# Embedding tower with pairwise interactions: the pair matmuls of a quarter in one batch, the gram sums behind it

## The chip, the cores and the metric

The kernel runs on one core of one Trainium2 chip. The metric is the device time of one execution in microseconds; lower is better.

## What is computed

For each of 1024 rows, 39 embedding vectors of 32 numbers are looked up, e[b, i, d]. Two layers of pairwise products follow, then a small dense tower. Cut to what matters:

```
conv1  = einsum("bid,bjd,ijk->bkd", e, e, W1)          # 39 x 39 pairs, k = 128
hidden1, final1 = conv1[:, :64], conv1[:, 64:]
conv2  = einsum("bid,bjd,ijk->bkd", e, hidden1, W2)     # 39 x 64 pairs, k = 128
z = sum over d of concat(final1, conv2)                 # 192 numbers a row
h = relu(concat(z, dense_ctx) @ W_top1 + b_top1)        # 512
h = relu(h @ W_top2 + b_top2)                           # 256
y = h @ W_top3
```

Only hidden1 is needed with d kept. For final1 and conv2 the sum over d can be taken first: the kernel forms, for each row b, the gram matrix of its 39 fields with the 64 hidden numbers and the 39 fields (103 x 39 sums over d), and multiplies that with the weights.

## The kernel before, in words

The batch is cut into 8 tiles of 128 rows and each tile into 4 quarters, 32 quarters in all (`end`). A quarter is 32 rows, 1024 columns (row, d), handled as two halves g of 512 columns.

**How one quarter passes through the engines.** POOL gathers the fields of a tile from HBM with one indirect transfer per field (L319, 39 a tile, fewer in the first two tiles) into a ring of five parts of 13 fields. DVE turns each part of the tile (`turn_fields`, L701) into `tok`, and ACT copies the fields twice beside themselves (`copy_fields`, L489) and into a block layout (`set_apart`, L501, `x_apart`). PE transposes the quarter into two PSUM banks, `fresh0` and `fresh1` (`transposes`, L349), and ACT copies them into `xt` (`keep_transposes`, L512). SP then builds four shifted copies of `xt`, the `arrays`, with eleven SBUF transfers (L298), and DVE multiplies arrays with each other: seven products k of two halves (`multiply`, L719). PE multiplies the products with the pair weights and accumulates over the seven k into the bank `acc` (`hidden`, L359; half g in PSUM partitions 0 to 63 or 64 to 127, each matmul of two instructions). ACT copies `acc` to `hidden_t` (`keep_hidden`, L519), PE turns it into `turned` (`turn_hidden`, L370), ACT copies that into `tok` beside the fields (`keep_turned`, L525). PE forms the gram matrices, one group of eight instructions per half (`gram_sums`, L384), ACT copies them into `m_sum` and `g_sum` (`keep_sums`, L540 and L545). Once per tile follow `layer2` (L395, L399), `tower1` (L409, L413), `tower2` (L421) and `tower3` (L428), in the quarters 1, 2, 3 and 0 of the next tiles.

**Buffers.** `xt`, `arrays`, `prod` and `x_apart` have two slots, one for even and one for odd quarters. In PSUM, `acc` has two banks (one per quarter in turn), `fresh` two, `turned` one, `misc` one, and `gram` two banks that hold one half's group at a time, so that the second group of a quarter waits until ACT has copied the first (`sums_kept`).

**What sets the order.** Each engine's program is written out by hand and runs in that order; semaphores join them. The order of PE in a quarter (L441 to L461) is: `hidden` for k = 0 to 3 (`FIRST = 4`), `layer2` in the quarters 4t+1, the first gram group of the quarter before, the transposes of quarter + 2, the tower step, `hidden` for k = 4 to 6, the second gram group of the quarter before, the turn of this quarter's hidden part. ACT's order (L596 to L622) is: `keep_turned` of the quarter before, late fields, `set_apart`, early fields, `keep_z`, the first half's sums, `keep_transposes` of quarter + 2, the tower's activations, `keep_hidden`, the second half's sums. In DVE's program the field transposes of the next tile stand ahead of the products of the next quarter (L754 to L766). The very last gram groups are drained by ACT and DVE together, and one of them goes into `acc` so that it needn't wait (L463, L767).

Of the kernel before, what the change touches and what calls it, by code (L numbers as in the profile page):

```python
# [42 lines left out]
FIRST = 4  # L43
# [72 lines left out]
def build(nc, ap, out):  # L116
# [9 lines left out]
    with ExitStack() as ctx:  # L126
# [61 lines left out]
        acc = ctx.enter_context(nc.psum_tensor("acc", [P, 2, 512], F32))  # L188
        fresh = [bank("fresh0"), bank("fresh1")]
        turned = bank("turned")  # L190
        misc = bank("misc")
        gram = ctx.enter_context(nc.psum_tensor("gram", [P, 2, 512], F32))
# [132 lines left out]
        def _(pe):  # L325
# [15 lines left out]
            def transposes(quarter):  # L341
                t, q = divmod(quarter, QUARTERS)
                pe.wait_ge(fields_copied, 2 * (t + 1))
                for g in range(2):
                    if quarter >= 1:

                        pe.wait_ge(xt_ready, 2 * (quarter - 1) + g + 1)
                    for u in range(QUAD):
                        last = nc.tensor.transpose(fresh[g][0:KX, u * P:(u + 1) * P],  # L349
                                                   tok[:, t % 2, q * STEP + g * QUAD + u, HALF:], cf("ident"))  # L350
                    last.then_inc(xtr_done, 1)

            def hidden(quarter, k):
                if k == 0 and quarter >= 2:
                    pe.wait_ge(hidden_ready, quarter - 1)
                rows = ROWS_OF[k]
                for g in range(2):
                    pe.wait_ge(prod_ready[k], 2 * quarter + g + 1)
                    last = nc.tensor.matmul(acc[g * HALF:(g + 1) * HALF, quarter % 2, :], w_pair[0:rows, k, :],  # L359
                                            prod[0:rows, quarter % 2, k, g * GT:(g + 1) * GT],  # L360
                                            start=(k == 0), stop=(k == NPROD - 1))
                if k == NPROD - 1:
                    last.then_inc(main_done, 1)

            def turn_hidden(quarter):
                pe.wait_ge(hidden_ready, quarter + 1)
                if quarter >= 1:
                    pe.wait_ge(hidden_turned, quarter)
                for u in range(QUAD):
                    last = nc.tensor.transpose(turned[:, u * P:(u + 1) * P], hidden_t[:, u * P:(u + 1) * P], cf("ident"))  # L370
                last.then_inc(htt_done, 1)

            def gram_sums(quarter, g, sums=gram):
                t, q = divmod(quarter, QUARTERS)
                pe.wait_ge(hidden_turned, quarter + 1)
                pe.wait_ge(apart_ready, quarter + 1)
                if quarter == 0 and g == 0:

                    pe.wait_ge(picked_ready, len(jobs))
                if sums is gram and (g == 1 or quarter >= 1):  # L380

                    pe.wait_ge(sums_kept[1 - g], quarter + g)
                for u in range(QUAD):
                    last = nc.tensor.matmul(sums[0:GR, u // 2, (u % 2) * QUAD * GI:(u % 2 + 1) * QUAD * GI],  # L384
                                            tok[:, t % 2, q * STEP + g * QUAD + u, 0:GR],
                                            x_apart[:, quarter % 2, g * QUAD + u, :], start=True, stop=True)
                last.then_inc(gram_done[g], 1)
# [53 lines left out]
            for quarter in range(end):  # L441
                t, q = divmod(quarter, QUARTERS)
                for k in range(FIRST):
# [3 lines left out]
                if quarter >= 1:  # L447
                    gram_sums(quarter - 1, 0)
                if quarter + 2 < end:
# [7 lines left out]
                for k in range(FIRST, NPROD):  # L457
                    hidden(quarter, k)
                if quarter >= 1:
                    gram_sums(quarter - 1, 1)  # L460
                turn_hidden(quarter)  # L461
            tower3(TILES - 2)
            gram_sums(end - 1, 0, acc)  # L463
            pe.wait_ge(last_kept, 1)
            gram_sums(end - 1, 1)
            pe.wait_ge(last_kept, 3)
# [6 lines left out]
        def _(act):  # L473
# [41 lines left out]
            def keep_hidden(quarter):  # L515
# [3 lines left out]
                nc.scalar.activation(hidden_t[:, :], acc[:, quarter % 2, :], copy).then_inc(hidden_ready, 1)  # L519
# [9 lines left out]
            def keep_sums(quarter, g, blocks=BLOCKS, of=gram):  # L529
# [6 lines left out]
                src = of[:, :, 0:2 * QUAD * GI].rearrange("p h (b i) -> p i h b", i=GI)  # L536
# [59 lines left out]
            for quarter in range(end):  # L596
# [3 lines left out]
                if quarter >= 1:  # L600
                    keep_turned(quarter - 1)
                if t + 1 < TILES and q == 2:
                    copy_fields(t + 1, CUT, GOES)
                set_apart(quarter)
                if t + 1 < TILES and q == 1:
                    copy_fields(t + 1, 0, CUT)
                if t >= 1 and q == 1:
                    keep_z(t - 1)
                if quarter >= 1:
                    keep_sums(quarter - 1, 0)  # L610
# [9 lines left out]
                keep_hidden(quarter)  # L620
                if 1 <= quarter < end - 1:
                    keep_sums(quarter - 1, 1)  # L622
            keep_turned(end - 1)
# [3 lines left out]
            keep_sums(end - 1, 0, [], acc)  # L627
# [8 lines left out]
        def _(dve):  # L636
# [130 lines left out]
            for quarter, g, of in ((end - 2, 1, gram), (end - 1, 0, acc), (end - 1, 1, gram)):  # L767
                dve.wait_ge(gram_done[g], quarter + 1)
                src = of[:, :, 0:2 * QUAD * GI].rearrange("p h (b i) -> p i h b", i=GI)
# [65 lines left out]
```

## Time and profile before

| what | value |
|---|---|
| median of 3 runs | 483.34 us (482.47 to 484.52) |
| profiled execution, its own time | 486.85 us |
| its span | 485.0 us |
| PE, PEld busy | 445.0 us (92%), 268.0 us |
| DVE, ACT, POOL busy | 335.2, 320.5, 296.1 us |
| mean granted TensorE clock | 0.968 |
| DMA, mean | 142 GB/s, 68.92 MB |

The span runs from the first to the last instruction; the time of the execution holds 1.85 us around it. Busy time of PE counts pipelined matmuls whose ends are modelled, so a busy PE has no gap but need not be at its peak. PEld, the weight loads, lies beside PE. SP issues the transfers of the arrays and does not count as busy. The time in a quarter is best read from the starts of its groups of instructions in the timeline.

### The profile page before, as it was taken

How to read it: one execution, taken by the hardware profiler on the slowest of the kernel's cores; microseconds unless marked ns; L12 is line 12 of the kernel's file. 1: busy time of each engine (PE TensorE's matmuls, PEld its weight loads, DVE VectorE, ACT ScalarE, POOL GpSimd, SP SyncE). 2: the span in 40 equal slices, each digit the busy share in tenths (PEclk: the TensorE clock that was granted, in tenths of full speed). 3: DMA queues.
4: the chain of work that ended last, by engine and by line, in shares of the span. 5: the costliest groups of instructions: out<-in, count | busy, mean ns of one | idle time of the engine just before them, and what ended most of it. 6: DMA issues, size and time to landing. Idle time of an engine off the chain costs nothing.

```text
span 485.0 us, 7912 instructions
## 1 busy us (share of the span) xinstructions
PE 445.0 (92%) x2664; PEld 268.0 (55%) x2664; DVE 335.2 (69%) x538; ACT 320.5 (66%) x805; POOL 296.1 (61%) x292
## 2 busy tenths in 40 slices
PE   3677497999999999999999999999999989999976
PEld 1345134454755475657554766565665645575565
DVE  4766489777948786788578867787778764872630
ACT  1104135887587869786987688777977667858722
POOL 5777777777777777777777777777777700000000
PEclk9958798999999999999999999999999999999989
DMA  5591666666566655666466636664666446644100
GB/s 149 159 308 44 169 168 149 166 170 162 127 158 170 163 136 141 170 169 156 113 172 162 176 89 168 167 169 113 169 165 175 105 118 156 161 122 107 40 1 1
DMA packets 33464, 68.92 MB, mean 142 GB/s; under 512 B 11080, under 2 KB 18720, under 8 KB 33296
## 3 DMA queue, kind: packets, MB, share of 16 engines
q1 hardware_dynamic: 23936, 63.61, 48.9%
q0 software_dynamic: 9216, 4.74, 6.1%
q8 instruction: 21, 0.34, 0.3%
q14 instruction: 19, 0.16, 0.1%
q10 hardware_dynamic: 272, 0.07, 0.1%
HBM read 12.15 MB, written 0.00 MB: 25 GB/s over the span
## 4 chain that ended last, share of the span: by engine, by line
POOL 42%; PE 16%; issue 15%; SPq 10%; DMA 8%; DVE 6%; ACT 3%; POOLq 0%; ACTq 0%; DVEq 0%
POOL x L319 42%; PE acc L359 7%; SPq L298 6%; DMA arrays<-xt 5%; DVE prod L719 4%; SPq L268 3%; PE gram L384 3%; PE misc L395 2%; DMA prod<-in_head_ids 2%; PE misc L421 1%; DMA x<-in_tbl,ids 1%; PE fresh L349 1%; DVE tok L701 1%; DVE prod L667 1%; DVE x L679 1%
## 5 line engine op out<-in xcount | busy, mean ns | idle before, releaser
L319 POOL DMA_INDIRECT x<-in_tbl,ids x288 | 295.9, 1028 | 91.1 <-issue 87.2
L359 PE MATMUL acc<-prod,w_pair 117*64 117x512 f32 (+1 forms) x896 | 214.2, 605 | 7.6 <-DVE prod L719 7.5
L719 DVE TENSOR_TENSOR prod<-xt,arrays 117x512 f32<-117x512 f32 (+1 forms) x256 | 166.7, 692 | 45.5 <-DMA arrays<-xt 45.3
L719 DVE TENSOR_TENSOR prod<-arrays 117x512 f32<-117x512 f32 x192 | 125.4, 694 | 58.3 <-DMA arrays<-xt 58.3
L359 PEld LDWEIGHTS acc<-prod,w_pair 117*64 117x64 f32 (+1 forms) x896 | 60.5, 137 | 115.1 <-issue 98.8
L384 PEld LDWEIGHTS gram<-x_apart,tok 128*103 128x103 f32 x504 | 66.6, 169 | 50.7 <-issue 50.7
L545 ACT ACTIVATE g_sum<-gram 32x192 f32<-32x192 f32 x305 | 87.1, 286 | 3.6
L384 PE MATMUL gram<-x_apart,tok 128*103 128x156 f32 x504 | 82.8, 308 | 4.6 <-ACT g_sum L545 3.5
L540 ACT ACTIVATE m_sum<-gram 64x320 f32<-64x320 f32 x126 | 53.4, 424 | 30.8 <-PE gram L384 29.8
L501 ACT ACTIVATE x_apart<-tok 32x312 f32<-32x312 f32 x128 | 59.5, 465 | 1.4
L512 ACT ACTIVATE xt<-fresh 117x512 f32<-117x512 f32 x64 | 35.0, 595 | 17.3 <-DVE prod L719 14.5
L489 ACT ACTIVATE tok<-tok 128x832 f32<-128x832 f32 (+1 forms) x32 | 21.9, 735 | 36.1 <-DVE tok L701 36.1
L395 PEld LDWEIGHTS misc<-m_sum,w_layer 128*128 128x128 f32 x320 | 37.7, 198 | 7.6 <-issue 5.7
L395 PE MATMUL misc<-m_sum,w_layer 128*128 128x128 f32 x320 | 39.2, 283 | 1.7 <-DVE g_sum L774 1.7
L349 PE MATMUL fresh<-const,tok 128*117 128x128 f32 x256 | 35.1, 283 | 4.8 <-ACT tok L489 4.8
L336 PE MATMUL gram<-prod 125*128 125x256 f32 x48 | 23.2, 629 | 15.7 <-DMA prod<-in_tbl 9.4
L349 PEld LDWEIGHTS fresh<-const,tok 128*117 128x117 f32 x256 | 32.3, 188 | 6.2 <-ACT tok L489 5.2
L519 ACT ACTIVATE hidden_t<-acc 128x512 f32<-128x512 f32 x32 | 19.1, 598 | 15.6 <-PE acc L359 15.2
L701 DVE STREAM_TRANSPOSE tok<-x 128x416 f32<-128x416 f32 x24 | 22.0, 961 | 8.2 <-DMA x<-in_tbl,ids 8.1
L336 PEld LDWEIGHTS gram<-prod 125*128 125x128 f32 x48 | 12.0, 291 | 26.5 <-DVE prod L655 19.3
L525 ACT ACTIVATE tok<-turned 128x512 f32<-128x512 f32 x32 | 19.3, 603 | 2.5 <-PE turned L370 1.8
L370 PE MATMUL turned<-const,hidden_t 128*128 128x128 f32 x128 | 19.9, 279 | 0.8 <-ACT hidden_t L519 0.7
(41 smaller groups left out, 194.9 us busy)
## 6 DMA issues: line engine op xcount, KB each, us to landing
arrays<-xt SPq DMA_DIRECT2D x352, 156.0 KB
x<-in_tbl,ids POOLq DMA_INDIRECT x288, 3.6
prod<-in_tbl SPq DMA_DIRECT2D x16, 125.0 KB
w_layer<-in_w_layer SPq DMA_DIRECT2D x1, 1280.0 KB, 14.3
prod<-in_head_ids SPq DMA_DIRECT2D x1, 768.0 KB, 9.6
prod<-in_head_ids SPq DMA_DIRECT2D x1, 512.0 KB, 9.7
w_top<-in_W_top SPq DMA_DIRECT2D x1, 512.0 KB, 10.5
w_final<-in_w_final SPq DMA_DIRECT2D x1, 384.0 KB, 6.4
```

The source lines that it names most:

```text
L298: sp.dma_start(arrays[row:row + rows, quarter % 2, a - 1, :], xt[field:field + rows, quarter % 2, :])\
L319: pool.indirect_dma_start(out=x[:, part % RING, i, :], out_offset=None, in_=ap[f"tbl_{f}"], in_offset=bass.IndirectOffsetOnAxis(ap=ids[:, ...
L336: last = nc.tensor.matmul(gram[:, at % 2, k * EACH * D:(k + 1) * EACH * D], one_hot[at % 2][0:rows, k * P:(k + 1) * P], tables[2 * i + k], ...
L349: last = nc.tensor.transpose(fresh[g][0:KX, u * P:(u + 1) * P], tok[:, t % 2, q * STEP + g * QUAD + u, HALF:], cf("ident"))
L359: last = nc.tensor.matmul(acc[g * HALF:(g + 1) * HALF, quarter % 2, :], w_pair[0:rows, k, :], prod[0:rows, quarter % 2, k, g * GT:(g + 1) ...
L384: last = nc.tensor.matmul(sums[0:GR, u // 2, (u % 2) * QUAD * GI:(u % 2 + 1) * QUAD * GI], tok[:, t % 2, q * STEP + g * QUAD + u, 0:GR], x ...
L395: nc.tensor.matmul(misc[:, 0:P], w_layer2[:, m, :], m_sum[:, m, :], start=(m == 0), stop=(m == HM - 1))
L501: last = nc.scalar.activation(x_apart[s * D:(s + 1) * D, quarter % 2, :, s * GI:(s + 1) * GI], tok[s * D:(s + 1) * D, t % 2, q * STEP:(q + ...
L512: nc.scalar.activation(xt[:, quarter % 2, g * GT:(g + 1) * GT], fresh[g][0:KX, :], copy)\
L540: last = nc.scalar.activation(to.rearrange("p m (h b) -> p m h b", h=2), src[0:HALF, half * HM:half * HM + fields, :, :], copy)
L545: last = nc.scalar.activation(to.rearrange("p m (h b) -> p m h b", h=2), src[HALF + row:HALF + row + rows, lo:hi, :, :], copy)
L719: nc.vector.tensor_tensor(prod[0:rows, quarter % 2, k, lo:hi], operands[0][:, lo:hi], operands[1][:, lo:hi], ALU.mult).then_inc(prod_ready ...
```

## The change

PE's order in a quarter becomes: all seven `hidden` k, `layer2` in the quarters 4t+1, both gram groups of the quarter before, the transposes of quarter + 2, the tower step, the turn. `acc` is one bank; the two halves' gram groups have two banks each (four in all); the turned hidden part goes into the bank `fresh[0]` of the transposes, so the turn waits until ACT has copied the first half of quarter + 2 out of it, and the transposes wait until ACT has copied the turned part. ACT's order becomes: `set_apart`, fields, `keep_hidden`, `keep_z`, `keep_transposes`, tower, `keep_turned`, both halves' sums of the quarter before. At the end four gram groups in place of three are drained by ACT and DVE together, and none goes into `acc`.

```diff
-FIRST = 4
...
-        acc = ctx.enter_context(nc.psum_tensor("acc", [P, 2, 512], F32))
+        acc = bank("acc")
         fresh = [bank("fresh0"), bank("fresh1")]
-        turned = bank("turned")
+        turned = fresh[0]
         misc = bank("misc")
-        gram = ctx.enter_context(nc.psum_tensor("gram", [P, 2, 512], F32))
+        gram = ctx.enter_context(nc.psum_tensor("gram", [P, 4, 512], F32))
...
                     if quarter >= 1:
                         pe.wait_ge(xt_ready, 2 * (quarter - 1) + g + 1)
+                        if quarter >= 3 and g == 0:
+                            pe.wait_ge(hidden_turned, quarter - 2)
...
             def hidden(quarter, k):
-                if k == 0 and quarter >= 2:
-                    pe.wait_ge(hidden_ready, quarter - 1)
+                if k == 0 and quarter >= 1:
+                    pe.wait_ge(hidden_ready, quarter)
...
             def turn_hidden(quarter):
                 pe.wait_ge(hidden_ready, quarter + 1)
+                pe.wait_ge(xt_ready, 2 * min(quarter + 2, end - 1) + 1)
...
-            def gram_sums(quarter, g, sums=gram):
+            def gram_sums(quarter, g):
...
-                if sums is gram and (g == 1 or quarter >= 1):
-                    pe.wait_ge(sums_kept[1 - g], quarter + g)
+                else:
+                    pe.wait_ge(sums_kept[g], quarter)
+                    if quarter == end - 1:
+                        pe.wait_ge(last_kept, g + 1)
...
             for quarter in range(end):
                 t, q = divmod(quarter, QUARTERS)
-                for k in range(FIRST):
+                for k in range(NPROD):
                     hidden(quarter, k)
                 if t >= 1 and q == 1:
                     layer2(t - 1)
                 if quarter >= 1:
                     gram_sums(quarter - 1, 0)
+                    gram_sums(quarter - 1, 1)
                 if quarter + 2 < end:
                     transposes(quarter + 2)
...
-                for k in range(FIRST, NPROD):
-                    hidden(quarter, k)
-                if quarter >= 1:
-                    gram_sums(quarter - 1, 1)
                 turn_hidden(quarter)
             tower3(TILES - 2)
-            gram_sums(end - 1, 0, acc)
-            pe.wait_ge(last_kept, 1)
+            gram_sums(end - 1, 0)
             gram_sums(end - 1, 1)
-            pe.wait_ge(last_kept, 3)
+            pe.wait_ge(last_kept, 4)
...
-                if quarter >= 1:
-                    keep_turned(quarter - 1)
-                if t + 1 < TILES and q == 2:
-                    copy_fields(t + 1, CUT, GOES)
                 set_apart(quarter)
                 if t + 1 < TILES and q == 1:
                     copy_fields(t + 1, 0, CUT)
+                if t + 1 < TILES and q == 2:
+                    copy_fields(t + 1, CUT, GOES)
+                keep_hidden(quarter)
                 if t >= 1 and q == 1:
                     keep_z(t - 1)
-                if quarter >= 1:
-                    keep_sums(quarter - 1, 0)
                 if quarter + 2 < end:
                     keep_transposes(quarter + 2)
...
-                keep_hidden(quarter)
+                keep_turned(quarter)
                 if 1 <= quarter < end - 1:
+                    keep_sums(quarter - 1, 0)
                     keep_sums(quarter - 1, 1)
-            keep_turned(end - 1)
+            keep_sums(end - 2, 0, [])
             keep_sums(end - 2, 1, [])
...
-            for quarter, g, of in ((end - 2, 1, gram), (end - 1, 0, acc), (end - 1, 1, gram)):
+            for quarter, g in ((end - 2, 0), (end - 2, 1), (end - 1, 0), (end - 1, 1)):
```

## Rows read from the trace of the kernel before

**Rows 1.** Page, the chain that ended last, share of the span by engine.
```profile
POOL 42%; PE 16%; issue 15%; SPq 10%; DMA 8%; DVE 6%; ACT 3%; POOLq 0%; ACTq 0%; DVEq 0%
```
**Rows 2.** Table by stage: stretch, length, busy time by engine, clock, DMA share, GB/s.
```profile
125.00:386.00 261.00, 261.00 (x1687) 160.29 (x1686) 198.64 (x316) 206.27 (x526) 202.15 (x194) 1.00 0.60 151
```
**Rows 3.** Timeline of PE, starts of pair batches: start, length, instruction (lengths cut by windows).
```profile
115.12 1.08 PE L359 MATMUL acc<-prod,w_pair 117*64 117x512 f32 x4
...
218.27 1.08 PE L359 MATMUL acc<-prod,w_pair 117*64 117x512 f32 x4
...
370.09 1.50 PE L359 MATMUL acc<-prod,w_pair 117*64 117x512 f32 x5
...
386.31 1.08 PE L359 MATMUL acc<-prod,w_pair 117*64 117x512 f32 x4
...
401.05 1.51 PE L359 MATMUL acc<-prod,w_pair 117*64 117x512 f32 x6
```
**Rows 4.** The gathers' group (busy, mean ns, idle before), and what waits for the last.
```profile
L319 POOL DMA_INDIRECT x<-in_tbl,ids x288 | 295.9, 1028 | 91.1 <-issue 87.2
...
391.46 0.96 DVE L701 STREAM_TRANSPOSE tok<-x 128x416 f32<-128x416 f32 x1 [5.83 <-DMA x<-in_tbl,ids]
...
393.54 1.13 PE L349 MATMUL fresh<-const,tok 128*117 128x128 f32 x8 [2.34 <-ACT tok L489]
```
**Rows 5.** Timeline, quarters 19, 23, 31: copies into xt (ACT), last products (DVE).
```profile
282.30 1.08 ACT L512 ACTIVATE xt<-fresh 117x512 f32<-117x512 f32 x2
...
300.83 1.33 DVE L719 TENSOR_TENSOR prod<-xt,arrays 78x512 f32<-78x512 f32 x2
...
332.90 1.08 ACT L512 ACTIVATE xt<-fresh 117x512 f32<-117x512 f32 x2
...
349.70 1.33 DVE L719 TENSOR_TENSOR prod<-xt,arrays 78x512 f32<-78x512 f32 x2
...
436.98 1.09 ACT L512 ACTIVATE xt<-fresh 117x512 f32<-117x512 f32 x2
...
454.72 1.28 DVE L719 TENSOR_TENSOR prod<-xt,arrays 78x512 f32<-78x512 f32 x2
```
**Rows 6.** Timeline of PE from quarter 28 on.
```profile
412.94 3.65 PE L359 MATMUL acc<-prod,w_pair 117*64 117x512 f32 x16
416.52 1.31 PE L384 MATMUL gram<-x_apart,tok 128*103 128x156 f32 x8
416.74 1.09 PE L384 MATMUL gram<-x_apart,tok 128*103 128x156 f32 x7
417.66 1.04 PE L349 MATMUL fresh<-const,tok 128*117 128x128 f32 x8
418.63 0.60 PE L428 MATMUL misc<-h,w_top 128*1 128x128 f32 x4
419.16 2.80 PE L359 MATMUL acc<-prod,w_pair 117*64 117x512 f32 x12
421.89 1.31 PE L384 MATMUL gram<-x_apart,tok 128*103 128x156 f32 x8
...
423.56 3.65 PE L359 MATMUL acc<-prod,w_pair 117*64 117x512 f32 x16
427.14 4.73 PE L395 MATMUL misc<-m_sum,w_layer 128*128 128x128 f32 x40
...
433.27 1.31 PE L384 MATMUL gram<-x_apart,tok 128*103 128x156 f32 x8
...
450.79 3.65 PE L359 MATMUL acc<-prod,w_pair 117*64 117x512 f32 x16
```
**Rows 7.** Timeline of PE, start of the last layer2.
```profile
467.94 6.09 PE L395 MATMUL misc<-m_sum,w_layer 128*128 128x128 f32 x40 [1.69 <-DVE g_sum L774]
```
**Rows 8.** Timeline: a last product of quarter 0 (DVE), the matmuls that waited for it.
```profile
63.91 0.68 DVE L719 TENSOR_TENSOR prod<-xt,arrays 78x512 f32<-78x512 f32 x1
...
64.72 1.03 PE L359 MATMUL acc<-prod,w_pair 78*64 78x512 f32 x4
```

More of the change, by code:

```diff
@@ L358, in hidden @@
                     pe.wait_ge(prod_ready[k], 2 * quarter + g + 1)
-                    last = nc.tensor.matmul(acc[g * HALF:(g + 1) * HALF, quarter % 2, :], w_pair[0:rows, k, :],
+                    last = nc.tensor.matmul(acc[g * HALF:(g + 1) * HALF, :], w_pair[0:rows, k, :],
                                             prod[0:rows, quarter % 2, k, g * GT:(g + 1) * GT],
@@ L376, in gram_sums @@
                 pe.wait_ge(apart_ready, quarter + 1)
-                if quarter == 0 and g == 0:
+                if quarter == 0:
                     pe.wait_ge(picked_ready, len(jobs))
-                if sums is gram and (g == 1 or quarter >= 1):
-                    pe.wait_ge(sums_kept[1 - g], quarter + g)
+                else:
+                    pe.wait_ge(sums_kept[g], quarter)
+                    if quarter == end - 1:
+                        pe.wait_ge(last_kept, g + 1)
                 for u in range(QUAD):
-                    last = nc.tensor.matmul(sums[0:GR, u // 2, (u % 2) * QUAD * GI:(u % 2 + 1) * QUAD * GI],
+                    last = nc.tensor.matmul(gram[0:GR, 2 * g + u // 2, (u % 2) * QUAD * GI:(u % 2 + 1) * QUAD * GI],
                                             tok[:, t % 2, q * STEP + g * QUAD + u, 0:GR],
@@ L518, in keep_hidden @@
                     act.wait_ge(htt_done, quarter)
-                nc.scalar.activation(hidden_t[:, :], acc[:, quarter % 2, :], copy).then_inc(hidden_ready, 1)
+                nc.scalar.activation(hidden_t[:, :], acc[:, :], copy).then_inc(hidden_ready, 1)
             def keep_turned(quarter):
@@ L527, in keep_turned, with keep_sums @@
                   .then_inc(hidden_turned, 1)
-            def keep_sums(quarter, g, blocks=BLOCKS, of=gram):
+            def keep_sums(quarter, g, blocks=BLOCKS):
                 act.wait_ge(gram_done[g], quarter + 1)
@@ L535, in keep_sums @@
                     act.wait_ge(z_done, quarter // QUARTERS)
-                src = of[:, :, 0:2 * QUAD * GI].rearrange("p h (b i) -> p i h b", i=GI)
+                src = gram[:, 2 * g:2 * g + 2, 0:2 * QUAD * GI].rearrange("p h (b i) -> p i h b", i=GI)
                 at = (quarter % QUARTERS) * 2 * GB + g * GB
@@ L626, in _ @@
             store_y(TILES - 2)
-            keep_sums(end - 1, 0, [], acc)
+            keep_sums(end - 1, 0, [])
             keep_sums(end - 1, 1, [])
@@ L766, in _ @@
                     add_z1(t - 1)
-            for quarter, g, of in ((end - 2, 1, gram), (end - 1, 0, acc), (end - 1, 1, gram)):
+            for quarter, g in ((end - 2, 0), (end - 2, 1), (end - 1, 0), (end - 1, 1)):
                 dve.wait_ge(gram_done[g], quarter + 1)
-                src = of[:, :, 0:2 * QUAD * GI].rearrange("p h (b i) -> p i h b", i=GI)
+                src = gram[:, 2 * g:2 * g + 2, 0:2 * QUAD * GI].rearrange("p h (b i) -> p i h b", i=GI)
                 at = (quarter % QUARTERS) * 2 * GB + g * GB
```

## The prediction

> **What bounds the kernel now.** I read the chain of waits first. It names the gathers of POOL for 42% of the span [rows 1], which only says that the chain passes through them where they happened to end last. The stage table is the better guide: from 125 to 386 us PE is busy in all 261 of 261 us, at the full granted clock (1.00, the 2.4 GHz level), while DVE, ACT and POOL have slack [rows 2]. So from about 125 us on a quarter costs what PE takes for it, and the starts of the pair batches give the pace: T5 at 115.12 and T25 at 370.09, 254.97 us for five tiles of four quarters, or 51.0 a tile; the later ones take 50.6 (T25 less T13 is 151.8 for three) [rows 3]. (Tq is the start of the pair matmuls of quarter q.)
>
> Two other streams run only a little below that pace. POOL issues 288 gathers at 1.028 us busy and 0.30 between them, some 383 us in all, so the last embedding field cannot be there much before 386: the last field transpose waited 5.83 us for it, started at 391.46, and PE stood idle 2.34 us behind it [rows 4]. And the arrays: from the copy of a turned quarter into xt to the last product of that quarter (11 SP transfers, their landing, then DVE) it takes 18.8, 17.1 and 17.9 us in the three places shown [rows 5]. This is the end of the copies' row to the end of the last products' row, for example 283.38 to 302.16. Mean: 17.9. Now nothing waits for this stage after 125 us, because the transposes of quarter q+2 go out in the middle of quarter q.
>
> **The change, part by part.** *One batch.* Sixteen pair instructions take 3.58 us from start to the next group's start (412.94 to 416.52), twelve take 2.73 (419.16 to 421.89), so two more cost 0.427 and each batch has 0.17 of its own; 28 in one batch take 6.14 where 3.58 + 2.73 = 6.31 stood. *Gram whole.* A gram group takes 1.14 (416.52 to 417.66), its first instruction 0.22 and the other seven 0.92 [rows 6]; the second group directly behind the first pays no 0.09 for the change of shape: 1.06, so 2.20 for both. The step from another shape into the second batch, 0.09, goes as well. PE's own sum falls by 0.17 + 0.08 + 0.09 = 0.34 a quarter.
>
> *The turned part in fresh[0].* turn_hidden now waits for ACT's copy of the first four transposes of quarter q+2. Those four are issued in 0.44, drain in 0.2, the copy takes 0.6 (half of a 1.08 row) [rows 5]: 1.3 after the transposes start, where PE is free at 0.9. That is 0.4 of stall in quarters 4t+1; in the others tower work lies between (0.53 from 418.63 to 419.16, or 1.8, as those quarters are 11.89 - 10.62 longer). Behind the waiting turn stands the next batch, nothing else. The new wait of transposes on hidden_turned is for a copy done 6 us before: nothing.
>
> *One bank for acc.* The next batch must wait for hidden's copy. The turn in front of it waits for that copy already, so this costs nothing; if the turn moved behind the batch it would cost the 0.6 copy each quarter. The Trainium skill ("PSUM — Partial Sum Buffer", Summary: rules for kernel authors) says to aim matmuls at another bank than the one being read; by that rule the change would lose the copy 32 times, some 19 us at 0.6 each, and the order of the turn is why I leave it out.
>
> *ACT.* The same instructions in another order; 206 busy of 261 us [rows 2], about 10.0 of the 12.65 that a quarter takes on average, and its last pieces (both keep_sums) are wanted only behind the next batch, 6.14 later. Its copy of late fields now stands before keep_hidden; if the gather were late, that copy and the xt copy would queue behind it, which the PE order needs anyway. I price it at nothing. *Tail.* The DVE copies of one more gram group (five) run under tower2 and the turn of the last quarter; PE no longer waits between the last two groups. An estimate of 0.3 gained before layer2, which starts at 467.94 [rows 7].
>
> So PE alone: 10.62 (412.94 to 423.56 [rows 6]) becomes 10.3, 16.2 (370.09 to 386.31) becomes 16.3 with the 0.4 stall, 11.89 (401.05 to 412.94) becomes 11.55, twice: 49.7 a tile against 50.6.
>
> **What is late next.** This is the step that decides. The transposes of quarter q+2 now stand behind *all* of batch q and both gram groups. So the last product of q gates the transposes of q+2, hence xt, the arrays, and the last product of q+2. The length of that loop: last product to batch end 1.08 (a product ending at 64.59, its matmuls from 64.72, two pairs of 0.43 and 0.09) [rows 8], grams 2.20, four transposes 0.64, the two copies 1.08, hand-offs 0.04, then 17.9 to the last product: 22.95 us for two quarters. In quarters 4t+1 layer2 (6.13, from 427.14 to 433.27 [rows 6]) lies inside it too. A tile holds two loops and one layer2: 2 x 22.95 + 6.13 = 52.0. That is above PE's 49.7, so PE will wait, about 1 us in every second quarter, inside the batch for products k = 5 and 6. Bounds by the rows: 17.1 gives 50.4 and 18.8 gives 53.8 a tile; I take the mean, as both ends lie in the same steady stretch.
>
> **The sum**, against the profiled execution (span 485.0, time 486.85; the median of the runs is 483.34, 3.5 lower, and I carry the difference over to it):
> - up to T5 both kernels wait for arrays; taken as no change, plus or minus 2.
> - T5 to T25: 5 x 52.0 = 260.2 against 254.97: +5.3.
> - T25 to T27: now 30.96, with the wait for the last gather. Afterwards T26 comes some 5 to 6 us later than 386.31 [rows 3] and the moved batch half and gram group lie before the gated transposes, so the gather no longer holds anything: 16.3 + 0.9 + 11.55 = 28.75: -2.2.
> - T27 to T31: 49.74 now (401.05 to 450.79 [rows 3, 6]); 11.55 + 0.4 + 10.3 + 16.3 + 10.7 (6.14 + 2.20 + 1.8 + 0.53, no transposes are left) = 49.25: -0.5.
> - the last batch: xt of quarter 31 is ready at T29 + 16.3, its last product 17.9 later, batch end at T29 + 35.3; PE alone would be there at 16.3 + 10.7 + 6.14 = 33.1: +2.2.
> - tail: -0.3.
>
> Sum +4.5, so 487.8.
>
> **The rivals.** *The arrays keep up, and PE's saving shows.* If the stage from xt to the last product takes 17.25 or less, a tile takes at most 50.8, PE reaches the transposes of quarter 28 before the last gather and the gather sets the time: they start at 393.54 as now, then 0.87 + 1.8 + 0.53 to T27 at 396.8, 4.3 before 401.05; up to T31 it gains 0.9, the last batch still loses 1.5 to its products, the tail gains 0.3: -4.0, or 479.3. For it: 17.1 occurs, the transfers run with 0.34 us less PE work around them, and a gap in SP's stream may shorten them. Against: two of three places are at 17.9 and above. The Trainium skill ("TensorEngine Tiling (Array Packing)", Key Properties) says that a switch of tiling mode drains the array; by that rule alone one switch in and out fewer per quarter is a pure gain. The rows agree that a switch costs something (0.09 each way), and this rival is where it would be kept. Chance 0.20.
>
> *The two cancel.* With 17.4 to 17.6 a tile takes 51.0 to 51.4, five tiles cost 0 to +2, what follows gives 1.3 back: 482 to 484. Chance 0.23.
>
> *The loop is longer than thought.* With 18.3 (nearer to the worst row, as SP now waits for xt more often) a tile is 52.8, +9.0 over five and +8.6 in all: 491.9. ACT late with keep_turned behind relu would add to the same side. It counts with the forecast as slower; the two together have 0.57, the forecast itself 0.40.
>
> **The range** runs from the first rival to this last one, with one us beyond each: 478.3 to 492.9. A change of 0.5% (2.4 us) is about what a measurement of this kernel can tell from none. Faster by more than that 0.20, within it 0.23, slower 0.57.
>
> **What would show it.** Right: T5 to T25 near 260; in the chain, arrays<-xt, SP and DVE's products in place of POOL; waits of the pair matmuls on DVE's products of 1 to 2 us in quarters 4t+1 and 4t+3; batches of 28 at 6.14 where they don't wait; gram pairs at 2.20; PE less than fully busy from 125 to 386; no wait for the last gather. Wrong: PE still full in that stretch and a wait for the gather above 2.34 us (the first rival); hidden's copy or the turned copy as the wait that ends last (then ACT's order is what I mis-priced); a longer or shorter stage from xt to the last product than 17.9 would mis-size the sum by 10 us for each 1 us.

## The result, and the profile after

The changed kernel takes **487.61 us**, the median of 8 runs (485.74 to 490.15), beside 484.5 for the kernel before (8 runs, 482.47 to 489.67). The ratio, here and below, leaves out executions that a slower state of the chip had lengthened, and so is not the quotient of the medians. It is 1.0075, with an interval of 1.0041 to 1.0109: slower by 0.75%, or 3.6 us, where the medians differ by 3.1. The forecast was 487.8, and +4.5.

The two profiled executions stand the other way round: the changed kernel's own time is 485.74 (span 483.9), the lowest of its runs, and the one of before, 486.85, lies above its median. So the difference is read stretch by stretch and not from the two spans. A second profile of the changed kernel (the run "changed again" below) has 487.54 and is read beside the first. Stretches by the starts of the pair batches, in us:

| stretch | before | changed | changed again | forecast of the difference | measured |
|---|---|---|---|---|---|
| start to T5 | 115.12 | 112.22 | 115.64 | 0, plus or minus 2 | -2.9, +0.5 |
| T5 to T25 | 254.97 | 258.17 | 258.28 | +5.3 | +3.2, +3.3 |
| T25 to T27 | 30.96 | 28.78 | 29.05 | -2.2 | -2.2, -1.9 |
| T27 to T31 | 49.73 | 49.06 | 49.06 | -0.5 | -0.7, -0.7 |
| T31 to the last layer2 | 17.16 | 18.33 | 17.97 | +2.2 - 0.3 | +1.2, +0.8 |
| last layer2 to the end | 17.09 | 17.36 | 15.73 | 0 | +0.3, -1.4 |

Page of the changed kernel: span, busy time by engine, the chain that ended last, and the gathers' group (busy, mean ns of one, idle before):

```profile
span 483.9 us, 7915 instructions
...
PE 444.8 (92%) x2664; PEld 275.0 (57%) x2664; DVE 336.8 (70%) x543; ACT 316.5 (65%) x800; POOL 293.1 (61%) x292
...
PE 84%; SPq 7%; DMA 3%; DVE 2%; issue 2%; ACT 2%; DVEq 0%
...
L320 POOL DMA_INDIRECT x<-in_tbl,ids x288 | 292.9, 1017 | 90.9 <-issue 87.5
```

POOL's gathers, 42% of the chain before [rows 1], are gone from it. Busy times have hardly moved. The same stretch of the stage table as in [rows 2], columns as there:

```profile
125.00:386.00 261.00, 259.51 (x1662) 163.72 (x1657) 192.43 (x305) 198.97 (x513) 200.18 (x195) 1.00 0.59 149
```

PE's busy time is 259.51 of 261 at full clock (1.00). From this row alone one would say that nothing waits, and it is wrong: the waits lie inside the matmuls, whose modelled time stretches while the next one waits for its operand. They are seen in the lengths of the batches. Timeline of PE in the changed kernel (start, length, instruction; groups overlap a little at their ends, so the distance of two starts is the better measure):

```profile
112.22 0.65 PE L362 MATMUL acc<-prod,w_pair 117*64 117x512 f32 x2
...
283.45 6.23 PE L362 MATMUL acc<-prod,w_pair 117*64 117x512 f32 x28
289.62 2.37 PE L391 MATMUL gram<-x_apart,tok 128*103 128x156 f32 x16
291.82 1.10 PE L352 MATMUL fresh<-const,tok 128*117 128x128 f32 x8
...
295.07 7.01 PE L362 MATMUL acc<-prod,w_pair 117*64 117x512 f32 x28
302.02 2.37 PE L391 MATMUL gram<-x_apart,tok 128*103 128x156 f32 x16
304.22 1.04 PE L352 MATMUL fresh<-const,tok 128*117 128x128 f32 x8
...
318.48 7.71 PE L362 MATMUL acc<-prod,w_pair 117*64 117x512 f32 x28
326.11 4.73 PE L402 MATMUL misc<-m_sum,w_layer 128*128 128x128 f32 x40
...
370.39 1.08 PE L362 MATMUL acc<-prod,w_pair 117*64 117x512 f32 x4
...
399.18 0.65 PE L362 MATMUL acc<-prod,w_pair 117*64 117x512 f32 x2
```

A batch that waits for nothing has the row length 6.23, and the next group starts 6.17 after it (quarter 18: 283.45 to 289.62). Quarter 19 takes 6.95 and quarter 21 takes 7.63. Measured from first to last instruction, where an unhindered batch has 5.64, the 21 batches of quarters 5 to 25 wait 9.0 us in all, 7.0 of it in odd quarters and 1.9 in the quarters 4t; the second profile has 9.4. What they wait for is in the view of waits (us in all, times, longest), and PE's weight loads show it where PE's busy time does not; behind it ACT, waiting for the transposes that now come late. Both lines are for the whole span:

```profile
PEld acc L362 <- DVE prod L721: 45.4, 122, 1.8
...
ACT xt L515 <- PE fresh L352: 36.0, 31, 2.1
```

The first of them again, from 125 to 386 us alone:

```profile
PEld acc L362 <- DVE prod L721: 20.2, 61, 0.5
```

In the kernel before the view has no such wait from 125 to 386 us (13.1 us, 24 times, over the whole span), and ACT waits for the transposes 4 times, 2.1 us in all.

One round of the loop, from quarter 19 to quarter 21, by the timelines of DVE and ACT in the changed kernel:

```profile
299.64 1.32 DVE L721 TENSOR_TENSOR prod<-xt,arrays 78x512 f32<-78x512 f32 x2
...
304.86 1.08 ACT L515 ACTIVATE xt<-fresh 117x512 f32<-117x512 f32 x2 [1.37 <-PE fresh L352]
...
323.73 1.33 DVE L721 TENSOR_TENSOR prod<-xt,arrays 78x512 f32<-78x512 f32 x2
```

The last product of quarter 19 ends at 300.96. The batch ends 1.06 later (302.02), the grams 2.20 later (304.22), the copies into xt begin 0.64 later and end at 305.94, and the last product of quarter 21 ends at 325.06, 19.1 behind xt. Then layer2 can start, 1.05 later. Each piece but the 19.1 is what the prediction took (1.08, 2.20, 0.64, 1.08). This stage of 19.1 is the longest of the odd quarters; the rest of the loop hardly scatters. In the odd quarters 5 to 25 xt is ready 3.93 us behind the end of the batch, or 10.05 where layer2 lies between, ACT's copies start 0.04 behind the fourth transpose, and the batch ends 1.06 to 1.22 behind its last product.

The last gather holds nothing any more. The field transpose that waited 5.83 us for it [rows 4] in the changed kernel's timeline of DVE, and its group (busy, mean, idle before):

```profile
388.42 0.96 DVE L703 STREAM_TRANSPOSE tok<-x 128x416 f32<-128x416 f32 x1
...
L703 DVE STREAM_TRANSPOSE tok<-x 128x416 f32<-128x416 f32 x24 | 21.9, 957 | 0.1
```

The end, timeline of PE: the last batch, its two gram groups with the end of the others' draining, and the last layer2, with 2.27 idle ahead where [rows 7] has 1.69:

```profile
448.23 7.48 PE L362 MATMUL acc<-prod,w_pair 117*64 117x512 f32 x28
455.64 2.37 PE L391 MATMUL gram<-x_apart,tok 128*103 128x156 f32 x16
...
461.96 2.34 PE L391 MATMUL gram<-x_apart,tok 128*103 128x156 f32 x16 [0.85 <-ACT m_sum L543]
466.56 5.69 PE L402 MATMUL misc<-m_sum,w_layer 128*128 128x128 f32 x34 [2.27 <-DVE g_sum L776]
```

### The profile page after: what moved, and what is told of

The parts are those of the page before. It is cut to its first block, busy times and chain, and to the rows that moved or that the text cites. A ratio compares the mean times of both kernels' runs of the same rounds, so it can differ in the third digit from the quotient of the medians.

```text
span 483.9 us, 7915 instructions
## 1 busy us (share of the span) xinstructions
PE 444.8 (92%) x2664; PEld 275.0 (57%) x2664; DVE 336.8 (70%) x543; ACT 316.5 (65%) x800; POOL 293.1 (61%) x292
## 4 chain that ended last, share of the span: by engine, by line
PE 84%; SPq 7%; DMA 3%; DVE 2%; issue 2%; ACT 2%; DVEq 0%
PE acc L362 42%; PE gram L391 15%; PE misc L402 8%; PE fresh L352 5%; SPq L269 3%; PE fresh L375 3%; SPq L299 3%; PE misc L428 3%; PE misc L406 2%; DMA prod<-in_head_ids 2%; PE misc L416 2%; PE misc L420 1%; DMA arrays<-xt 1%; PE misc L435 1%; PE gram L337 1%
## 5 line engine op out<-in xcount | busy, mean ns | idle before, releaser
L320 POOL DMA_INDIRECT x<-in_tbl,ids x288 | 292.9, 1017 | 90.9 <-issue 87.5
L362 PE MATMUL acc<-prod,w_pair 117*64 117x512 f32 (+1 forms) x896 | 219.0, 605 | 6.7 <-DVE prod L721 6.6
L362 PEld LDWEIGHTS acc<-prod,w_pair 117*64 117x64 f32 (+1 forms) x896 | 70.7, 137 | 132.3 <-issue 84.2
L548 ACT ACTIVATE g_sum<-gram 32x192 f32<-32x192 f32 x300 | 85.4, 285 | 3.5
L391 PE MATMUL gram<-x_apart,tok 128*103 128x156 f32 x512 | 75.7, 301 | 0.9 <-ACT m_sum L543 0.9
L543 ACT ACTIVATE m_sum<-gram 64x320 f32<-64x320 f32 (+1 forms) x128 | 53.8, 420 | 2.0 <-PE gram L391 0.5
L337 PE MATMUL gram<-prod 125*128 125x256 f32 x48 | 20.4, 568 | 18.0 <-DVE prod L657 14.1
L522 ACT ACTIVATE hidden_t<-acc 128x512 f32<-128x512 f32 x32 | 19.1, 596 | 14.6 <-PE acc L362 13.9
L375 PE MATMUL fresh<-const,hidden_t 128*128 128x128 f32 x128 | 19.9, 278 | 3.6 <-issue 3.3
L528 ACT ACTIVATE tok<-fresh 128x512 f32<-128x512 f32 x32 | 19.4, 605 | 5.5 <-PE fresh L375 5.2
L554 ACT ACTIVATE z_odd<-misc 64x128 f32<-64x128 f32 x8 | 2.2, 273 | 31.6 <-PE misc L406 28.7
```

Of the source, the lines that this page charges most:

```text
L320: pool.indirect_dma_start(out=x[:, part % RING, i, :], out_offset=None, in_=ap[f"tbl_{f}"], in_offset=bass.IndirectOffsetOnAxis(ap=ids[:, ...
L337: last = nc.tensor.matmul(gram[:, at % 2, k * EACH * D:(k + 1) * EACH * D], one_hot[at % 2][0:rows, k * P:(k + 1) * P], tables[2 * i + k], ...
L362: last = nc.tensor.matmul(acc[g * HALF:(g + 1) * HALF, :], w_pair[0:rows, k, :], prod[0:rows, quarter % 2, k, g * GT:(g + 1) * GT], start= ...
L391: last = nc.tensor.matmul(gram[0:GR, 2 * g + u // 2, (u % 2) * QUAD * GI:(u % 2 + 1) * QUAD * GI], tok[:, t % 2, q * STEP + g * QUAD + u, ...
L543: last = nc.scalar.activation(to.rearrange("p m (h b) -> p m h b", h=2), src[0:HALF, half * HM:half * HM + fields, :, :], copy)
L548: last = nc.scalar.activation(to.rearrange("p m (h b) -> p m h b", h=2), src[HALF + row:HALF + row + rows, lo:hi, :, :], copy)
```

## The experiments

The theory: one round of the loop (last product, batch end, grams, transposes, xt, arrays, last product) is longer than two quarters of PE, because the grams and the rest of the batch now stand in it. Its rivals: that PE, DVE or ACT itself lost time; that the shared banks do it; that the gathers set the time.

**1. Transposes ahead of the grams, in odd quarters.** This is to take 2.20 us out of the loop. It also puts the grams between the transposes and the turn that waits for their bank.

```diff
+                if quarter + 2 < end and quarter % 2 == 1:
+                    transposes(quarter + 2)
                 if quarter >= 1:
                     gram_sums(quarter - 1, 0)
                     gram_sums(quarter - 1, 1)
-                if quarter + 2 < end:
+                if quarter + 2 < end and quarter % 2 == 0:
                     transposes(quarter + 2)
```

> The changed kernel, with the transposes of quarter + 2 ahead of the two gram groups in odd quarters (in even ones they stay behind). Theory (the loop from the last product of a quarter over the transposes and the arrays to the last product of quarter + 2 sets the pace): both loops of a tile lose 2.2 us and fall to about 47 us a tile, below PE's own 49.4, so the pair batches run at 6.14 us without waits for products, T5 to T25 goes from 258 to about 250, and the last gather holds the transposes of quarter 28 again; time 478 to 481. Rival 1 (the shared bank and the single acc bank cost the time): they are untouched, 487.6 within 1.5. Rival 2 (the last gather sets the time of the changed kernel already): 487.6 within 1.5.

Measured: **478.74** (6 runs, 478.07 to 481.64), ratio to before 0.9888 (0.9835 to 0.9941). It beats both kernels, 1.1% below the one before. T5 to T25 is 252.32, where the changed kernel has 258.17 and about 250 was expected; the batches of quarters 5 to 25 wait 5.5 instead of 9.0, and not nothing, as expected. And what the changed kernel hid comes back. Page of this kernel, its chain and the group of field transposes:

```profile
POOL 61%; issue 19%; PE 16%; DMA 1%; ACT 1%; DVE 1%; POOLq 0%; ACTq 0%
...
L705 DVE STREAM_TRANSPOSE tok<-x 128x416 f32<-128x416 f32 x24 | 22.3, 961 | 17.6 <-DMA x<-in_tbl,ids 17.4
```

Its timeline, PE around quarter 21 and DVE's wait for the last gather:

```profile
322.39 4.73 PE L402 MATMUL misc<-m_sum,w_layer 128*128 128x128 f32 x40
...
328.51 1.13 PE L352 MATMUL fresh<-const,tok 128*117 128x128 f32 x8
329.48 2.28 PE L391 MATMUL gram<-x_apart,tok 128*103 128x156 f32 x16
331.60 0.60 PE L375 MATMUL fresh<-const,hidden_t 128*128 128x128 f32 x4
332.13 6.23 PE L362 MATMUL acc<-prod,w_pair 117*64 117x512 f32 x28
...
389.81 0.99 DVE L705 STREAM_TRANSPOSE tok<-x 128x416 f32<-128x416 f32 x1 [5.53 <-DMA x<-in_tbl,ids]
```

The transposes still wait for the whole batch and for layer2; only the grams are out of the way. The turn follows the grams at once, with no wait. So the gain of 5.85 us from T5 to T25 has two parts: the batches wait 3.9 less, and a quarter 4t+1 without a wait takes 15.90 and not 16.38, as the stall ahead of the turn is gone (2.4 in five tiles). The single batch and the single bank for acc are as in the changed kernel, so the loss did not lie in them. The stall is what the shared bank of the turned part costs in this order, and no run removes it alone.

The loop lost less than the 2.20 that the expectation counts. From the end of a batch to xt it takes 7.94 in the quarters 4t+1 (10.05 in the changed kernel), but 3.2 in 4t+3 (3.93), because there ACT comes late. Timelines of ACT and PE in quarter 15 of this kernel:

```profile
249.24 1.91 ACT L506 ACTIVATE x_apart<-tok 32x312 f32<-32x312 f32 x4
249.51 1.13 PE L352 MATMUL fresh<-const,tok 128*117 128x128 f32 x8
251.17 0.60 ACT L524 ACTIVATE hidden_t<-acc 128x512 f32<-128x512 f32 x1
251.66 1.08 ACT L517 ACTIVATE xt<-fresh 117x512 f32<-117x512 f32 x2
```

`set_apart` and the copy of the hidden part stand ahead of the copies into xt, which start some 1.45 behind the fourth transpose. The batches of 4t+3 have stopped waiting (0.07 us in all), those of 4t+1 have not (5.3). ACT's order, which the prediction priced at nothing, costs nothing in the changed kernel, but it is part of the loop here.

**2. The same, ahead of layer2 too.** In odd quarters the transposes follow the batch directly, and ACT copies them ahead of `keep_z`.

```diff
+                if quarter + 2 < end and quarter % 2 == 1:
+                    transposes(quarter + 2)
                 if t >= 1 and q == 1:
                     layer2(t - 1)
...
-                if quarter + 2 < end:
+                if quarter + 2 < end and quarter % 2 == 0:
                     transposes(quarter + 2)
...
+                if quarter + 2 < end:
+                    keep_transposes(quarter + 2)
                 if t >= 1 and q == 1:
                     keep_z(t - 1)
-                if quarter + 2 < end:
-                    keep_transposes(quarter + 2)
```

> As the run before, but in odd quarters the transposes go directly behind the pair batch, ahead of layer2 too, and ACT copies them ahead of z. Theory: the loop is off the path already, so layer2's 6.1 us out of it bring at most 1 us more: 477 to 481. Rival 1: 487.6 within 1.5. A reading in which layer2 in the loop is what matters and the gram groups are not: this run 478 to 481 and the run before 485 to 488.

Measured: 479.75 (6 runs, 476.67 to 480.21), ratio 0.9892 (0.9839 to 0.9945), the same as the first. T5 to T25 is 250.64 against 252.32, but the wait for the last gather is 5.47, as in the first. The batches of 4t+3, whose loop holds layer2, had stopped waiting in the first experiment already, so a further cut of that loop has little to give. The reading in which only layer2 matters falls with the 478.74 of the first experiment. And PE meets the last gather in both: from T26 to T27 it takes 11.93 and 12.20, where 11.62 is the length without a wait.

**3. The other direction: transposes behind the tower step.**

```diff
-                if quarter + 2 < end:
-                    transposes(quarter + 2)
...
+                if quarter + 2 < end:
+                    transposes(quarter + 2)
                 turn_hidden(quarter)
```

> The changed kernel with the transposes of quarter + 2 moved behind the tower step. Theory: in quarters 4t+3 tower2's 1.8 us enters the loop, 1.8 more a tile and some 10 in all, seen as longer waits for products in the batches of quarters 4t+1: 495 to 499, T5 to T25 about 267. Rival 1 (the turn's wait for the copy of the shared bank): 0.4 us ahead of the turn in three more quarters of a tile, 9 us in all, seen as gaps ahead of the turn with the batches unchanged. Rival 2: no change before 386 us matters, 488 to 490.

Measured: 496.39 (6 runs, 492.9 to 497.14), ratio 1.0228 (1.0172 to 1.0284). T5 to T25 is 266.96 (113.56 to 380.52). Timeline of PE in this kernel:

```profile
113.56 1.08 PE L362 MATMUL acc<-prod,w_pair 117*64 117x512 f32 x4
...
316.45 0.63 PE L375 MATMUL fresh<-const,hidden_t 128*128 128x128 f32 x4 [0.30 <-issue]
...
327.66 0.63 PE L375 MATMUL fresh<-const,hidden_t 128*128 128x128 f32 x4 [0.30 <-issue]
328.22 7.10 PE L362 MATMUL acc<-prod,w_pair 117*64 117x512 f32 x28
...
380.52 1.94 PE L362 MATMUL acc<-prod,w_pair 117*64 117x512 f32 x8
```

The size is as forecast from the loop, and the longer waits lie where the theory put them: the batches of 4t+1 wait 10.0 us in quarters 5 to 25 where 4.8 stood, and in 4t+3 it takes 5.71 from the end of the batch to xt where 3.93 stood. But the profile shows two causes and not one. All batches together wait 11.3 us, only 2.3 more than in the changed kernel, and PE now stands 0.30 ahead of the turn in every quarter, since nothing lies between the transposes and the turn that needs their bank: without waits a tile takes 51.4 and not 50.0 (16.38, 12.04, 12.04, 10.97 in the order 4t+1, 4t+2, 4t+3, 4t), 7.2 of the 8.8 us from T5 to T25. This is nearly what rival 1 forecast (9). The stall lies outside the loop, so by the theory it takes the place of waits and adds nothing to them; that is argued, and the total cannot tell the two apart.

**4. The new banks in the old PE order**, a first try. PE's loop is that of before (`FIRST = 4`); ACT's order stayed that of the changed kernel, but for the copy of the hidden part, which went back behind the tower's activations.

```diff
+FIRST = 4
...
-                for k in range(NPROD):
+                for k in range(FIRST):
                     hidden(quarter, k)
...
-                    gram_sums(quarter - 1, 1)
...
+                for k in range(FIRST, NPROD):
+                    hidden(quarter, k)
+                if quarter >= 1:
+                    gram_sums(quarter - 1, 1)
...
-                keep_hidden(quarter)
...
+                keep_hidden(quarter)
                 keep_turned(quarter)
```

> The banks of the changed kernel (one for acc, four for gram, the turned part in the bank of the transposes) with the order of before on PE: the batch split at k = 4, transposes behind the first gram group; on ACT the copy of the hidden part moves behind the tower's activations, as it was. Theory: the order costs the time, not the banks; the loop starts at k = 3 again, a tile takes PE's 50.4 to 50.6: 484 to 486, within 0.3% of the kernel before. Rival 1 (the banks cost the time): 487.6 or more, as the split costs PE another 0.3 us a quarter.

Measured: 526.27 (6 runs, 525.23 to 528.46), ratio 1.0872: a miss of 41 us, and no test of the banks. Timelines of PE and ACT in a quarter 4t+2 of this kernel:

```profile
310.63 1.48 ACT L552 ACTIVATE g_sum<-gram 32x192 f32<-32x192 f32 x5
312.12 1.90 ACT L508 ACTIVATE x_apart<-tok 32x312 f32<-32x312 f32 x4
...
314.05 1.03 ACT L496 ACTIVATE tok<-tok 128x416 f32<-128x416 f32 x2
...
315.13 1.69 PE L353 MATMUL fresh<-const,tok 128*117 128x128 f32 x8 [3.44 <-ACT tok L496]
```

PE reaches the transposes in the middle of the batch, but ACT's copy of the late fields (314.05), on which they wait, stands behind both halves' sums (the last of them at 310.63) and `set_apart` (312.12). Stage table of the same place, columns as in [rows 2]:

```profile
311.70:315.10 3.40, 0.00 (x0) 0.00 (x0) 2.53 (x4) 3.29 (x8) 2.49 (x4) 1.00 0.64 164
315.10:319.00 3.90, 3.87 (x20) 3.87 (x21) 2.94 (x6) 1.20 (x2) 3.17 (x3) 0.56 0.27 74
319.00:322.00 3.00, 3.00 (x18) 1.27 (x17) 2.15 (x4) 1.14 (x4) 2.21 (x3) 1.00 0.68 177
```

The idle 3.44 us cost more than themselves: behind them the granted clock is 0.56 on the mean of the next 3.9 us, most of it at the lower level of 1.2 GHz, and the eight transposes take 1.69 where quarter 19 of the changed kernel had 1.04. A quarter 4t+2 takes 17.22 (306.80 to 324.02) where 11.88 is the length in the old order; with 1.8 more in each quarter 4t+1 (layer2 waits 1.70 there for ACT's sums) this is the whole miss. PE's order could not be undone here without ACT's.

**5. The banks only**, with PE's and ACT's order both of before: one bank for acc, four for the grams, the turned part in `fresh[0]`.

```diff
-        acc = ctx.enter_context(nc.psum_tensor("acc", [P, 2, 512], F32))
+        acc = bank("acc")
...
-        turned = bank("turned")
+        turned = fresh[0]
...
-        gram = ctx.enter_context(nc.psum_tensor("gram", [P, 2, 512], F32))
+        gram = ctx.enter_context(nc.psum_tensor("gram", [P, 4, 512], F32))
...
```

> The kernel before with the banks of the change alone: one bank for acc, four for gram, the turned part in the bank of the transposes, with the waits that these need; PE's and ACT's orders are those of before throughout. (In the earlier try ACT's copy of late fields stayed behind both halves' sums, which held the transposes in the middle of a batch, 3.4 us a tile and more; here it stands where it stood.) Theory: the order costs the time, not the banks: ratio to the kernel before 0.997 to 1.003, T5 to T25 254 to 256. Rival 1 (the banks cost the time): ratio 1.006 or more.

Measured: ratio 0.9993 (0.9946 to 1.004); the medians, 486.03 of 12 runs and 484.06 of 29, lie 0.4% apart. T5 to T25 is 254.73 (before: 254.97), and the quarters without a wait take the same as before, to 0.02 us. In the old order the banks cost nothing that these runs can tell.

**6. The first experiment with fewer gathers.** From the third tile on, the first field of each of the 18 parts is not gathered (18 of 288 transfers); those fields keep old values. It asks what the kernel would take if the gathers did not set T26.

```diff
+                        if t >= HEAD and i == 0:
+                            continue
...
-                    dve.wait_ge(gathered[part % RING], 16 * PART * ((part - first) // RING + 1))
+                    dve.wait_ge(gathered[part % RING], 16 * (PART - 1) * ((part - first) // RING + 1))
```

> The kernel with the odd quarters' transposes ahead of the gram groups, and one gather in 13 left out from the third tile on (18 of 288; those fields keep old values). Theory: that kernel is held by the gathers, so 18 x 1.32 = 24 us fewer on POOL let PE run at its own pace, 49.4 a tile, with no wait of the field transposes: 4 to 6 us less, 473 to 476. If PE's own pace already held: no change, 478 to 481.

Measured: 476.1 (6 runs, 474.76 to 478.08), ratio 0.9833 (0.9777 to 0.9889), just above the 473 to 476 expected. No field transpose waits; T5 to T25 is 250.71, or 50.1 a tile, 0.7 over the 49.4 expected. Of this 0.6 are batches of 4t+1 that still wait for products, with xt ready only 3.2 behind the batch's end in 4t+3 here too. Against the first experiment the ratio falls by 0.55%, and the two intervals overlap. Of the 4.0 us between the two spans, 1.6 lie behind the start of the last layer2, where the clock differs (see the last section), and the quarter from T26 to T27, where PE waited for the last gather, is 0.3 shorter. So the gathers lie on the path of the first experiment, as its chain says, but what they cost it is not shown to be more than this.

**7. The changed kernel with the same 18 gathers left out.**

> The changed kernel with the same 18 gathers left out. Theory: it waits for the loop, not for gathers, so only a shorter stage from xt to the last product helps (a tenth of a us in it is 1 us): 484 to 488, T5 to T25 above 254. Rival 2 (the last gather sets the time of the changed kernel): as much gained as in the kernel with the transposes ahead of the gram groups, 482 or less.

Measured: 488.65 (12 runs, 483.83 to 491.04), ratio 1.008 (1.0037 to 1.0122), as slow as with all gathers and just above the 484 to 488 expected; rival 2 needed 482 or less. T5 to T25 is 261.81 in its profile. The gathers are not what the changed kernel waits for.

**8. The changed kernel again**, unaltered, for the scatter.

> The changed kernel itself, beside the three others on the same chip: 486 to 489, ratio to the kernel before 1.004 to 1.011.

Measured: 488.61 (12 runs, 486.54 to 493.23), ratio 1.009 (1.0053 to 1.0127). Its stretches stand in the first table.

**9. The kernel before with the same 18 gathers left out.**

> The kernel before with the same 18 gathers left out. If PE's own pace holds the kernel before up to 386 us and the last gather only at the end, 2.3 to 2.9 us go and 481 to 482.5 are left; the rest of the way to the kernel with odd transposes ahead and fewer gathers (476) is then what one batch a quarter saves on PE. If the gathers don't hold the kernel before at all: no change, 484 to 486.

Measured: 482.2 (12 runs, 480.49 to 484.62), ratio 0.9963 (0.9927 to 0.9999). T25 to T27 falls from 30.96 to 28.10: the last gather held up the kernel before by about 2 us (1.8 by the ratio, 2.9 in this stretch of the two profiles). The fifth experiment, with every gather and the same order, has 28.10 as well in its profile, where PE came 2.3 later to T25 (372.39): the wait depends on when PE gets there. From 9 to 6, neither held by gathers, the time falls by 6.1 us (482.2 to 476.1), of which 4.8 lie in T5 to T25 (255.48 to 250.71) and 1.1 in T27 to T31: this is what the order of the sixth is worth, the single batch and the whole grams in it, with 3.8 us of waits left in its batches of 4t+1.

## Why the prediction came out right

**The loop: right, and shown.** The step that decided, that the last product of q gates the transposes of q+2, is what the trace shows piece by piece. A tile takes 51.65 us (258.17 / 5) where 52.0 was forecast. The stage from xt to the last product averages 17.7 over the odd quarters 7 to 25 (17.8 in the second profile), not 17.9, and 2 x 22.75 + 6.13 is 51.6. Taking the grams out of the loop gave back all of the loss and more, lengthening it cost 8 to 9 us, both with a stall ahead of the turn that goes or comes beside it, and taking gathers away gave nothing. The 17.9 itself was in part a lucky sample. It is the mean of three places of the kernel before, and over the odd quarters 7 to 25 the same stage takes 18.3 there. With 18.3 the prediction would have been its third case, 52.8 a tile and 491.9.

**Where the waits lie: partly.** They were forecast at about 1 us in quarters 4t+1 and 4t+3. They are 0 to 1.5 in 4t+1, 0 to 0.8 in 4t+3, and also 0 to 0.6 in the quarters 4t, which the prediction left free; in the second profile 0 to 1.1, 0.4 to 1.5 and 0.2 to 1.1.

**PE's own sum: right in kind, too large.** The quarters without a wait take 16.38, 11.62, 11.56 and 10.44 (in the order 4t+1, 4t+2, 4t+3, 4t), 50.0 a tile against the forecast 49.7. With the old order in the fifth experiment they are 16.22, 11.88, 11.88 and 10.62, so the order saves 0.6 a tile, not 0.9. The grams are at 2.20 and the unhindered batch at 6.17 (2.20 and 6.14 forecast). The stall for the shared bank is there in 4t+1, as the timeline of PE in the changed kernel shows:

```profile
281.56 1.04 PE L352 MATMUL fresh<-const,tok 128*117 128x128 f32 x8
282.89 0.63 PE L375 MATMUL fresh<-const,hidden_t 128*128 128x128 f32 x4 [0.30 <-issue]
```

The idle shown is 0.30; from the start of the transposes to that of the turn it is 1.33, where the forecast had 1.3.

**One bank for acc: right.** The fifth experiment, with all the banks of the change, stands at 0.9993; the turn in front of the next batch waits for hidden's copy in any case. The Trainium skill ("PSUM — Partial Sum Buffer", Summary: rules for kernel authors) advises another bank than the one being read; the 19 us by that rule did not appear, since here the wait was already paid by the turn.

**The gather, T27 to T31 and the end: right, the end smaller.** T25 to T27 is 28.78 (28.75 forecast) and T27 to T31 49.06 (49.25). The last batch waits 1.25 and 0.9 in the two profiles, forecast 2.2. Up to the last layer2 the end costs +1.2 and +0.8, forecast +1.9. The forecast's 49.25 has 0.4 of stall in quarter 27, where by its own account tower2 lies between; the first rival's gain of 0.9 up to T31 is the same sum without it, and quarter 27 took 11.56.

**Rival 1** fell: the arrays do not keep up in this order. Its condition can be made, though. With the grams out of the loop, PE meets the last gather again, at 478.7 us where the rival said 479.3; as the gather costs PE only 0.3 there, that the two numbers agree does not show the rival's sum. The Trainium skill ("TensorEngine Tiling (Array Packing)", Key Properties) says that a switch of tiling mode drains the array. The runs go the same way, 6.1 us from the ninth to the sixth, but with the batch's own cost and the rest of the order in it; no run shows the switch alone.

**Two signs were wrong.** PE was to be visibly less busy from 125 to 386, and it is busy for 259.51 of 261. The chain was to show arrays, SP and DVE in POOL's place, and it says PE 84%, SPq 7%, DMA 3%, DVE 2%. Both views take a stretched matmul for work; the waits of PEld and the lengths of the batches had to be read.

**What stays open.** The ratio gives 3.6 us, while the stretches from T5 to the last layer2 add up to +1.5 in both profiles (+3.2 - 2.2 - 0.7 + 1.2 and +3.3 - 1.9 - 0.7 + 0.8). The profile of the seventh run, in the same order, has 261.81 from T5 to T25, 3.6 more than the other two, so that stretch scatters by more than the rest of the difference; how often it is long, three profiles can't tell. Counted from the start, the last layer2 begins at 466.56, 470.00 and 471.25 in the three profiles of the changed order, and at 467.94 and 466.63 in the two of the old order with all gathers: 2.0 more on the mean. That the median came within 0.2 us of the forecast is in part luck. From T5 to T25 the forecast was 248.5 of PE's own and 11.7 of waits, and 250.0 and 8.2 were measured, so two terms missed in opposite directions; and the 487.8 was counted from 483.34, while the kernel before stood at 484.5 beside the result.

## What to carry to other kernels

Merging two batches on the busiest engine also moves everything that stood between them: follow each moved instruction through the other engines back to the engine itself, and compare the length of that loop with the time in which the engine goes round. Where the loop is the longer, take something out of it (here two lines, 2.2 us of grams) before giving up the merger, and look which engine's order holds the shorter loop (here ACT's, by 1.45 us in every second round). Where matmuls are pipelined, look for their waits in the lengths of batches and in the weight loads' waits, not in the busy share.

## What the runs showed that was not expected

**The last layer2 runs at either of two speeds.** It follows the same idle 2.27 us in both profiles of the changed kernel, but the mean granted clock is 0.69 in one and 1.00 in the other. Stage table of the changed kernel:

```profile
466.50:472.00 5.50, 5.44 (x34) 5.44 (x35) 0.01 (x1) 0.00 (x0) 0.00 (x0) 0.69 0.01 3
```

The same of "changed again":

```profile
470.00:476.00 6.00, 6.00 (x64) 5.83 (x64) 0.00 (x0) 0.00 (x0) 0.00 (x0) 1.00 0.01 3
```

And its start in the timeline of PE there, where the 40 instructions take 4.73:

```profile
470.00 4.73 PE L402 MATMUL misc<-m_sum,w_layer 128*128 128x128 f32 x40 [2.27 <-DVE g_sum L776]
```

From the start of layer2 to the end it is 17.36 in the first and 15.73 in the second, 1.6 us from run to run with the same program. All eleven profiles fall into these two groups: 17.1 to 17.4 in five of them, 15.7 in six.

**The start scatters by as much as the whole effect.** T5 lies between 112.22 and 117.66 in the ten profiles of kernels that differ little up to there (115.12 before, 112.22 and 115.64 for the same changed kernel), and the stage from xt to the last product takes 16.5 to 19.7 us from quarter to quarter of the changed kernel. A single profile can't settle 3 us here, and two profiles of the same kernel differed by 3.4 in T5 alone.
